# A causal mask moved from TensorE matmuls to a GpSimd select, in the first attention of a decoder layer

## The chip, the cores and the metric

One NeuronCore of a Trainium2 chip runs the whole layer in one launch. The metric is the device time of one execution in microseconds (us); the profile is of one execution, and its span runs from the first to the last instruction of the program.

## The reference

Input `x` is (2, 256, 128), all in float32. The layer is three residual blocks:

```
x = x + attn(layernorm(x))            # 16 heads of 8, q = rope(x Wq), k = v = layernorm(rope(x Wkv))
x = x + cross(layernorm(x), ctx)      # one head of 128, ctx has 512 rows
x = x + ffn(layernorm(x))             # ffn = plain 16-head attention, then 8 experts of 512, two of them weighted
```

The first attention splits the 256 positions at 192. Queries 0 to 191 see the keys 0 to 191, all of them. Queries 192 to 255 see the keys 0 to 191 and, causally, the keys 192 to their own position. So the only entries that must be kept out lie in the last 64 keys: key k from 192 on is seen by query q only where q >= k. The attention inside `ffn`, called the second attention here, has no mask at all, the same number of heads and of the same size.

## The kernel before, in words

Both attentions run through one function, `attention(a)`, with a = 1 for the masked one and a = 2 for the plain one. Its work is cut into eight steps i (0 to 7, `NG = 8`); a step is four heads of one batch (`GH = 4`). The engines' programs are written out by hand, each in its own order, with semaphores between them; nothing is reordered by a planner.

What one step takes, engine by engine:

- TensorE `scores(i, n)`, n = 0 to 3 (L1127): query-major scores into the two banks of `SA`, used for nothing but the row maxima. In the first attention the queries below 128 read 384 of 512 columns, and for the others a small mask matmul (L1103) fills the last 64 keys first.
- VectorE `maxima` (L731): two reductions behind the first pair of scores, two behind the second. In the first attention a `free_keys` (L859) stands between the two pairs of steps 2 to 5; it turns a mask of the later cross attention from float32 into bytes, SBUF to SBUF.
- GpSimd `max_parts(a, i)` (L376, L378): two short operations that split the maxima in a high and a low part.
- TensorE `max_T(i)` (L1135, L1138): queries and maxima into `PM`; ScalarE copies that to `qm` (L477).
- TensorE `scores_T(i, p)`, p = 0 and 1 (L1159): key-major scores of two heads each, the maximum already subtracted, into `ST[:, p]`. Each of its matmuls contracts over 26 rows that start at row 32 j for head j. In the first attention each `scores_T(i, p)` first writes the mask with two matmuls of an identity by a table of 0 and -1e30 (L1150), for the keys 128 to 255 of its two heads, and the scores are added on top.
- ScalarE `exponentials(i, p)` (L491): `pt[:, i % 2]` from `ST[:, p]`.
- TensorE `values(i, kb)` (L1179): the probabilities times the values, into `OT`; the values carry a column of ones, so the sum of the probabilities comes with it. ScalarE copies `OT` to `ots`.

TensorE's order in the middle of the attention is, for i from 1 to 5: `scores(i + 2, 0 and 1)`, `scores_T(i, 0 and 1)`, `max_T(i + 1)`, `scores(i + 2, 2 and 3)`, `values(i - 1)`. After that come `scores_T(6)`, `max_T(7)`, the transposes of the first results (`out_T`, L1191), `values(5)`, `scores_T(7, 0)`, `output_T`, `scores_T(7, 1)`, the projection of batch 0 and `values(6)`. `values(i)` waits for both exponentials of its step, for the values' tile `vp`, and for the copy of `OT` of the step before. GpSimd does nothing in the first attention but `max_parts`; behind it come the normalisations of the next blocks (`inv_std`).

Of the kernel before, what the change touches and what calls it, by code (L numbers as in the profile page):

```python
# [16 lines left out]
ALU = mybir.AluOpType  # L17
# [8 lines left out]
P = 128  # L26
B, SEQ, D = 2, 256, 128
T = B * SEQ
NBLK = T // P
HALVES = SEQ // P  # L30
H = 16
DH = D // H
LAT = 64
CTXL = SEQ - LAT
# [9 lines left out]
GH = 4  # L44
NG = B * H // GH
# [33 lines left out]
def decoder_layer(nc, x, ctx_in, xmask, const, mask_rows, w_attn, w_ffn, rows, cols, w1, w2, b2, out):  # L79
    with ExitStack() as stack:  # L80
        def sb(name, shape, dt=F32):
            return stack.enter_context(nc.sbuf_tensor(name, shape, dt))
# [9 lines left out]
        def sem(name):  # L92
            if name not in sems:
                sems[name] = stack.enter_context(nc.semaphore(name))
            return sems[name]
# [51 lines left out]
        pt = sb("pt", [P, 2, GH, HALVES, SEQ])  # L147
# [53 lines left out]
        def heads_of(t, b):  # L201
            return t[:, b, :, :].rearrange("p q (h d) -> p q h d", d=DH)
# [21 lines left out]
        def of_batch(b):  # L224

            return slice(b * HALVES, (b + 1) * HALVES), slice(b * SEQ, (b + 1) * SEQ)
# [10 lines left out]
        def values_of(b):  # L237

            return vp[:, :, b * H:(b + 1) * H, 0:DH]
# [10 lines left out]
        for a in (1, 2):  # L250
            for i in range(1, NG):
                kz_uses[a, i] = 1 + sum(j % NKZ == i % NKZ for _, j in kz_uses)
# [94 lines left out]
        def _(pool):  # L347
# [10 lines left out]
            def inv_std(stats, ready, at=slice(0, NBLK), b=0):  # L358

                pool.wait_ge(sem(stats), b + 1)  # L360
                pool.tensor_scalar(veps[:, at], mv[:, at, 1], EPS, None, ALU.add).then_inc(sem(ready), 1)  # L361
                pool.wait_ge(sem(ready), 2 * b + 1)
                pool.tensor_tensor(rstd[:, at], veps[:, at], neghalf[:, at], ALU.pow).then_inc(sem(ready), 1)  # L363

            def max_parts(a, i):

                u = i % 2
                s = sem(f"msplit{a}")
                m = mx[:, u, :].rearrange("p (j q) -> p q j", q=HALVES)
                zero = zeros[:, :].rearrange("p (j q) -> p q j", q=HALVES)  # L370

                def part(n):
                    return mparts[:, u, :, :].rearrange("p q (j r) -> p q j r", r=GROW)[:, :, :, PROD + n]

                pool.wait_ge(sem(f"max{a}"), (i + 1) * GH)
                pool.tensor_tensor(part(0), m, zero, ALU.add).then_inc(s, 1)  # L376
                pool.wait_ge(s, i + 1)
                pool.tensor_tensor(part(1), m, part(0).bitcast(F32), ALU.subtract).then_inc(sem(f"mparts{a}"), 1)  # L378
# [12 lines left out]
            def query_low(b):  # L391

                tokens = of_batch(b)[1]
                pool.wait_ge(sem("qhi1"), b + 1)
                pool.tensor_tensor(qhl[:, 1, tokens], qf[:, tokens], qhl[:, 0, tokens].bitcast(F32), ALU.subtract).then_inc(
                    sem("qlo1"), 1)

            def key_values(b):

                pool.wait_ge(sem("kv1"), b + 1)  # L400
                pool.tensor_copy(values_of(b), heads_of(kvr, b)).then_inc(sem("vp1"), 1)
# [15 lines left out]
            key_values(0)  # L417
            query_low(1)
            key_values(1)
            for i in range(NG):  # L420
                max_parts(1, i)
            for b in range(B):
                inv_std("stats1", "rstd1", of_batch(b)[0], b)
            inv_std("statsf", "rstdf", of_batch(0)[0], 0)
# [620 lines left out]
        def _(pe):  # L1045
# [44 lines left out]
            def attention(a):  # L1090
# [51 lines left out]
                def scores_T_begin(i, p):  # L1142

                    if p == 0:
                        pe.wait_ge(sem(f"qm{a}"), i + 1)
                    if i:
                        pe.wait_ge(sem(f"exp{a}"), i * 2 + p - 1)
                    if a == 1:
                        for jj in range(2):
                            mm(ST[:, p, jj * T + SEQ:(jj + 1) * T], identb[:, :], masks[:, M_ST:M_END], start=True, stop=True,  # L1150
                               skip_group_check=True)

                def scores_T_half(i, p, kb):

                    b, g = i // GH, i % GH
                    for jj in range(2):
                        j = 2 * p + jj
                        rows = slice(j * GROW, j * GROW + LIVE)
                        last = mm(ST[:, p, (jj * HALVES + kb) * SEQ:(jj * HALVES + kb + 1) * SEQ],  # L1159
                                  qk[rows, b, g, 1, kb * P:(kb + 1) * P], qm[rows, i % 2, :],  # L1160
                                  start=a == 2, stop=True, skip_group_check=a == 1)
                    if kb == HALVES - 1:
                        last.then_inc(sem(f"st{a}"), 1)

                def scores_T(i, p):

                    scores_T_begin(i, p)
                    for kb in range(HALVES):
                        scores_T_half(i, p, kb)

                def values(i, kb):

                    if kb == 0:
                        pe.wait_ge(sem(f"exp{a}"), 2 * i + 2)
                        pe.wait_ge(sem(f"vp{a}"), i // GH + 1)
                        if i:
                            pe.wait_ge(sem(f"ots{a}"), i)
                    for j in range(GH):
                        last = mm(OT[j * VROW:(j + 1) * VROW, 0:SEQ], vp[:, kb, i * GH + j, :], pt[:, i % 2, j, kb, :],  # L1179
                                  start=kb == 0, stop=kb == HALVES - 1, tile_position=(0, j * VROW))  # L1180
                    if kb == HALVES - 1:
                        last.then_inc(sem(f"pv{a}"), 1)
# [69 lines left out]
                for i in range(1, NG - 2):  # L1252
                    scores(i + 2, 0)
                    scores(i + 2, 1)
                    scores_T(i, 0)
                    scores_T(i, 1)
                    max_T(i + 1)
                    scores(i + 2, 2)
                    scores(i + 2, 3)
                    values(i - 1, 0)  # L1260
                    values(i - 1, 1)
# [4 lines left out]
                out_T(0)  # L1266
                out_T(1)
                values(NG - 3, 0)
                values(NG - 3, 1)
                scores_T(NG - 1, 0)  # L1270
# [26 lines left out]
            for b in range(B):  # L1297
                pe.wait_ge(sem("actT0"), b + 1)
                for n in range(b * HALVES, (b + 1) * HALVES):
                    last = mm(ST[:, 1, n * 2 * D:(n + 1) * 2 * D], actT[:, n * P:(n + 1) * P], wa[:, A_KV:A_KV + 2 * D],  # L1300
                              start=True, stop=True)
                last.then_inc(sem("kv_proj"), 1)
                for n, w in enumerate((A_Q, A_QR)):
                    last = mm(ST[:, 0, b * T + n * SEQ:b * T + (n + 1) * SEQ], wa[:, w:w + D], actT[:, of_batch(b)[1]],
                              start=True, stop=True)
# [170 lines left out]
            for fb in range(FB):  # L1476
                c = slice(F + fb * D, F + (fb + 1) * D)
                pe.wait_ge(sem("hlo"), (E - 1) * FB + fb + 1)
                for b in range(B):
# [3 lines left out]
                    last = mm(last_bank[b], wlo[:, 1, c], hhi[:, fb, tokens], start=False, stop=fb == FB - 1)  # L1483
# [78 lines left out]
```

## Time and profile before

| what | value |
|---|---|
| device time, 3 runs | 198.73, 196.74, 198.52 us; median 198.52 us |
| profiled execution | 197.32 us, of which the span is 195.5 us |
| TensorE busy, mean granted clock | 166.0 us (85%), 0.971 of full speed |
| VectorE busy | 130.5 us (67%) |
| ScalarE busy | 111.3 us (57%) |
| GpSimd busy | 57.9 us (30%) |

The first attention's steps lie at about 33 to 67 us of the span, the second's at about 105 to 130 us. A busy share is an average over stages with different limits, and TensorE's matmuls are pipelined, so that one matmul's duration is longer than the distance to the next: distances between starts tell the rate. "Idle before" an operation, with an arrow, names who ended the wait.

### The profile page before, as it was taken

What the parts mean: (1) busy time and instruction counts of PE and PEld (TensorE: products, weight loads), DVE (VectorE), ACT (ScalarE), POOL (GpSimd) and SP (SyncE); (2) the same over time, 40 slices, a digit from 0 to 9 for tenths busy, and PEclk for the clock granted to TensorE, in tenths of its full rate; (3) what the DMA queues carried; (4) which work ended last, traced back from release to release, by engine and by line L of the source; (5) the groups of instructions that cost most, each with busy time, mean ns of one, the idle gap of its engine ahead of it and who ended that gap; (6) DMA issues with size and microseconds to landing.
All of it is one profiled execution on the core that took longest, in us unless ns stands there. A gap on an engine that the chain in (4) does not pass through costs nothing.

```text
span 195.5 us, 3392 instructions
## 1 busy us (share of the span) xinstructions
PE 166.0 (85%) x1164; PEld 114.5 (59%) x1164; DVE 130.5 (67%) x315; ACT 111.3 (57%) x191; POOL 57.9 (30%) x96
## 2 busy tenths in 40 slices
PE   0497889999999977788889999968998999999950
PEld 0285566556555537476555555636965777777830
DVE  0558697765562365768768785266667977877885
ACT  3733663466766525471256788912938788887700
POOL 7331220100000101101315103111007956567533
PEclk9999999999999996999999999999699999999995
DMA  5995011110000000001104230000003554432201
GB/s 181 329 281 198 8 32 30 30 34 16 0 3 0 3 0 0 0 0 27 35 15 132 66 92 0 3 0 0 3 0 120 151 160 134 136 107 57 55 2 54
DMA packets 12276, 12.20 MB, mean 62 GB/s; under 512 B 1266, under 2 KB 9052, under 8 KB 12260
## 3 DMA queue, kind: packets, MB, share of 16 engines
q1 hardware_dynamic: 10752, 10.26, 18.2%
q10 hardware_dynamic: 1508, 1.73, 2.7%
q8 instruction: 9, 0.15, 0.4%
q14 instruction: 7, 0.06, 0.1%
HBM read 10.34 MB, written 0.28 MB: 54 GB/s over the span
## 4 chain that ended last, share of the span: by engine, by line
PE 48%; DVE 20%; issue 9%; POOL 9%; ACT 9%; DMA 2%; POOLq 0%; DVEq 0%; ACTq 0%
PE OT L1179 7%; PE SA L1127 7%; PE ST L1159 5%; DVE mx L731 5%; POOL wlo L410 3%; PE ST L1150 2%; DMA x<-x_dram 2%; PE PM L1135 2%; PE ST L1349 2%; POOL kres L443 2%; ACT qk L502 2%; PE ST L1413 2%; ACT pt L600 2%; POOL rstd L363 1%; PE SA L1059 1%
## 5 line engine op out<-in xcount | busy, mean ns | idle before, releaser
L731 DVE TENSOR_REDUCE mx<-SA 128x2 f32<-128x512 f32 (+1 forms) x64 | 39.4, 656 | 13.9 <-PE SA L1127 12.8
L491 ACT ACTIVATE pt<-ST 128x1024 f32<-128x1024 f32 x32 | 32.7, 1026 | 10.8 <-PE ST L1159 10.8
L971 DVE TENSOR_TENSOR hlo<-ST,hhi 128x512 fp32r<-128x512 f32 x32 | 21.9, 691 | 7.0 <-ACT ST L664 5.7
L1127 PE MATMUL SA<-kz,qk 128*128 128x512 f32 (+1 forms) x56 | 22.1, 450 | 0.5
L664 ACT ACTIVATE ST<-ST,colp 128x512 f32<-128x512 f32 x32 | 20.0, 656 | 0.6 <-PE ST L1415 0.6
L376 POOL TENSOR_TENSOR mparts<-mx,zeros 128x8 fp32r<-128x8 f32 x16 | 3.4, 212 | 49.3 <-DVE mx L731 49.3
L1179 PE MATMUL OT<-pt,vp 128*32 128x256 f32 x256 | 17.1, 385 | 0.0
L408 POOL TENSOR_TENSOR wlo<-wraw,whi 128x512 fp32r<-128x512 f32 x8 | 10.3, 1291 | 21.5 <-ACT whi L561 21.5
L1413 PE MATMUL ST<-xhi,whi 128*128 128x512 f32 (+1 forms) x36 | 15.1, 419 | 1.9 <-POOL wlo L410 1.3
L663 ACT ACTIVATE hhi<-ST,colp 128x512 fp32r<-128x512 f32 x16 | 11.0, 688 | 7.1 <-PE SA L1424 7.1
L361 POOL TENSOR_SCALAR veps<-mv 128x2 f32<-128x2 f32 x10 | 2.2, 219 | 40.9 <-DVE mv L698 27.8
L1127 PEld LDWEIGHTS SA<-kz,qk 128*128 128x128 f32 x56 | 9.9, 191 | 7.4 <-issue 4.2
L1415 PE MATMUL ST<-xhi,wlo 128*128 128x512 f32 (+1 forms) x36 | 13.9, 386 | 0.0
L1414 PE MATMUL ST<-xlo,whi 128*128 128x512 f32 (+1 forms) x36 | 13.9, 385 | 0.0
L1159 PE MATMUL ST<-qm,qk 26*128 26x256 f32 x128 | 12.8, 328 | 0.7 <-ACT qm L477 0.7
L1159 PEld LDWEIGHTS ST<-qm,qk 26*128 26x128 f32 x128 | 7.7, 183 | 7.0 <-issue 6.0
L968 DVE CAST hhi<-ST 128x512 fp32r<-128x512 f32 x16 | 10.9, 681 | 1.0 <-ACT ST L664 1.0
L1424 PE MATMUL SA<-hhi,wlo 128*128 128x512 f32 x28 | 10.9, 391 | 0.0
L1422 PE MATMUL SA<-hhi,whi 128*128 128x512 f32 x28 | 10.9, 390 | 0.0
L1423 PE MATMUL SA<-hlo,whi 128*128 128x512 f32 x28 | 10.9, 390 | 0.0
L1413 PEld LDWEIGHTS ST<-xhi,whi 128*128 128x128 f32 x36 | 7.4, 207 | 5.8 <-issue 2.9
L410 POOL TENSOR_TENSOR wlo<-wraw,whi 128x512 fp32r<-128x512 f32 x8 | 10.3, 1290 | 1.7 <-ACT whi L561 1.7
(261 smaller groups left out, 356.6 us busy)
## 6 DMA issues: line engine op xcount, KB each, us to landing
wraw<-w_dram SPq DMA_DIRECT2D x16, 256.0 KB, 3.1
qres<-scr_comb SPq DMA_DIRECT2D x8, 256.0 KB, 3.2
kz<-qk SPq DMA_DIRECT2D x56, 24.0 KB
xm<-xmask_dram SPq DMA_DIRECT2D x1, 1024.0 KB, 7.3
cst<-const_dram SPq DMA_DIRECT2D x1, 520.0 KB, 7.1
cx<-ctx_in_dram ACTq DMA_DIRECT2D x1, 512.0 KB, 9.5
rw<-rows_dram ACTq DMA_DIRECT2D x1, 460.0 KB, 8.5
cst<-const_dram ACTq DMA_DIRECT2D x1, 384.0 KB, 7.5
```

What stands on the lines that cost most here:

```text
L410: last = pool.tensor_tensor(wlo[:, 1 - u, F:2 * F], wraw[:, u, F:2 * F], whi[:, 1 - u, F:2 * F].bitcast(F32), ALU.subtract)
L491: act.activation(pt[:, i % 2, 2 * p:2 * p + 2, :, :].rearrange("p j k q -> p (j k q)"), ST[:, p, :], ACT.Exp, scale=1.0 if a == 1 else flo ...
L663: act.activation(hhi[:, fb, :], hidden_bank(fb), ACT.Gelu, bias=bias)
L664: act.activation(hidden_bank(fb), hidden_bank(fb), ACT.Gelu, bias=bias).then_inc(sem("gelu"), 1)
L731: dve.tensor_reduce(at[:, n, :] if i == 0 else at[:, 2 * pair:2 * pair + 2, q], SA[:, n % 2, :].rearrange("p (j k) -> p j k", j=2)[:, :, 0 ...
L971: dve.tensor_tensor(hlo[:, fb, :], hidden_bank(fb), hhi[:, fb, :].bitcast(F32), ALU.subtract).then_inc(sem("hlo"), 1)
L1127: last = mm(SA[:, n % 2, :].rearrange("p (j k) -> p j k", j=2)[:, :, 0:keys], qk[:, b, g, 0, q * P:(q + 1) * P], kz[:, i % NKZ, 2 * pair:2 ...
L1159: last = mm(ST[:, p, (jj * HALVES + kb) * SEQ:(jj * HALVES + kb + 1) * SEQ], qk[rows, b, g, 1, kb * P:(kb + 1) * P], qm[rows, i % 2, :], s ...
L1179: last = mm(OT[j * VROW:(j + 1) * VROW, 0:SEQ], vp[:, kb, i * GH + j, :], pt[:, i % 2, j, kb, :], start=kb == 0, stop=kb == HALVES - 1, ti ...
L1413: mm(bank, whi[:, s, c], xhi[:, tokens], start=True, stop=False)
L1414: mm(bank, whi[:, s, c], xlo[:, tokens], start=False, stop=False)
L1415: last = mm(bank, wlo[:, s, c], xhi[:, tokens], start=False, stop=True)
```

## The change

In steps 0 to 6 of the first attention `scores_T` no longer writes the mask (28 of the 32 matmuls of L1150 go), and its score matmuls start their banks themselves. The exponential then runs over unmasked scores, and GpSimd sets the barred entries of `pt` to zero afterwards: one `affine_select` for a step, in place, over 64 partitions (the keys 192 to 255) by 4 heads by 256 queries. It keeps an entry where q - 192 - (partition within the 64) >= 0. It waits for both exponentials of its step, and stands in GpSimd's order behind the `max_parts` of two steps later. `values(i, 0)` gets one more wait, for the select of its step. Step 7 keeps its mask matmuls. The numbering of GpSimd's queue afterwards: `max_parts` 0, 1, 2, select 0, `max_parts` 3, select 1, and so on to `max_parts` 7, select 5, select 6.

```
+            def causal(i, last, count):
+                late = pt[LAT:P, i % 2, :, HALVES - 1, :]
+                pool.wait_ge(sem(last), count)
+                pool.wait_ge(sem("exp1"), 2 * i + 2)
+                pool.affine_select(late, late, [[0, GH], [1, SEQ]], ALU.is_ge, 0.0, base=-CTXL, channel_multiplier=-1).then_inc(
+                    sem("causal"), 1)
+                pool.wait_ge(sem("causal"), i + 1)
+
             for i in range(NG):
                 max_parts(1, i)
+                if i > 1:
+                    causal(i - 2, "mparts1", i + 1)
+            causal(NG - 2, "mparts1", NG)
...
-                    if a == 1:
+                    if a == 1 and i == NG - 1:
                         for jj in range(2):
                             mm(ST[:, p, jj * T + SEQ:(jj + 1) * T], identb[:, :], masks[:, M_ST:M_END], start=True, stop=True,
                                skip_group_check=True)
...
-                                  start=a == 2, stop=True, skip_group_check=a == 1)
+                                  start=(a, i) != (1, NG - 1), stop=True, skip_group_check=(a, i) == (1, NG - 1))
...
                         pe.wait_ge(sem(f"exp{a}"), 2 * i + 2)
+                        if a == 1 and i < NG - 1:
+                            pe.wait_ge(sem("causal"), i + 1)
```

## Rows read from the trace of the kernel before

**Rows 1.** Page, part 4: shares of the chain that ended last.
```profile
PE 48%; DVE 20%; issue 9%; POOL 9%; ACT 9%; DMA 2%; POOLq 0%; DVEq 0%; ACTq 0%
```

**Rows 2.** Chain in order of time, first attention: start us, us, what.
```profile
43.74 0.43 PE ST L1159 x4
45.38 1.00 PE OT L1179 x16
```

**Rows 3.** Timeline, TensorE, one step of the first attention: start, us, line.
```profile
42.13 0.62 PE L1127 MATMUL SA<-kz,qk 128*128 128x384 f32 x2
42.59 0.39 PE L1150 MATMUL ST<-masks,identb 128*128 128x256 bf16 x2
42.91 0.50 PE L1159 MATMUL ST<-qm,qk 26*128 26x256 f32 x4
...
44.10 0.39 PE L1135 MATMUL PM<-qk,csr 128*128 128x256 f32 x1
...
44.50 0.23 PE L1103 MATMUL SA<-masks,identb 128*128 128x128 bf16 x1
...
45.31 1.07 PE L1179 MATMUL OT<-pt,vp 128*32 128x256 f32 x16
46.31 0.62 PE L1127 MATMUL SA<-kz,qk 128*128 128x384 f32 x2
```

**Rows 4.** Timeline, TensorE, one step of the second attention.
```profile
111.03 0.73 PE L1127 MATMUL SA<-kz,qk 128*128 128x512 f32 x2
111.69 0.52 PE L1159 MATMUL ST<-qm,qk 26*128 26x256 f32 x8
112.14 0.39 PE L1135 MATMUL PM<-qk,csr 128*128 128x256 f32 x1
...
114.35 0.73 PE L1127 MATMUL SA<-kz,qk 128*128 128x512 f32 x2
```

**Rows 5.** Timeline, VectorE, around steps 2 and 4.
```profile
33.23 1.28 DVE L731 TENSOR_REDUCE mx<-SA 128x2 f32<-128x512 f32 x2
35.51 1.02 DVE L731 TENSOR_REDUCE mx<-SA 128x2 f32<-128x384 f32 x2 [1.00 <-PE SA L1127]
...
43.55 0.42 DVE L859 TENSOR_SCALAR free_key<-xm 128x512 uint8<-128x512 f32 x1
45.05 1.29 DVE L731 TENSOR_REDUCE mx<-SA 128x2 f32<-128x512 f32 x2 [1.09 <-PE SA L1127]
```

**Rows 6.** Timeline, TensorE, step 6: its masks and the product behind it.
```profile
58.83 0.39 PE L1150 MATMUL ST<-masks,identb 128*128 128x256 bf16 x2
...
60.34 0.38 PE L1135 MATMUL PM<-qk,csr 128*128 128x256 f32 x1
```

**Rows 7.** Timeline, GpSimd, one step of the first attention.
```profile
46.42 0.21 POOL L376 TENSOR_TENSOR mparts<-mx,zeros 128x8 fp32r<-128x8 f32 x1 [3.67 <-DVE mx L731]
46.71 0.22 POOL L378 TENSOR_TENSOR mparts<-mx,mparts 128x8 fp32r<-128x8 f32 x1
```

**Rows 8.** GpSimd's groups by line and shape: busy us, mean ns.
```profile
L408 POOL TENSOR_TENSOR wlo<-wraw,whi 128x512 fp32r<-128x512 f32 x8 | 10.3, 1291 | 21.5 <-ACT whi L561 21.5
...
L355 POOL MEMSET kz<- 128x1024 f32 x1 | 1.0, 958 | 0.0
```

**Rows 9.** Timelines of GpSimd and VectorE: one copy, twice, and its neighbour.
```profile
22.06 0.63 POOL L401 COPY vp<-kvr 128x256 f32<-128x256 f32 x1
27.92 0.40 POOL L401 COPY vp<-kvr 128x256 f32<-128x256 f32 x1 [1.96 <-DVE kvr L841]
...
22.01 0.42 DVE L826 TENSOR_TENSOR qf<-qf,rope 128x256 f32<-128x256 f32 x1
```

**Rows 10.** Timeline, ScalarE, step 2 of the first attention.
```profile
43.46 1.03 ACT L491 ACTIVATE pt<-ST 128x1024 f32<-128x1024 f32 x1 [0.80 <-PE ST L1159]
44.69 0.39 ACT L477 ACTIVATE qm<-PM 128x256 fp32r<-128x256 f32 x1 [0.21 <-PE PM L1138]
```

**Rows 11.** Stretches of time: engines' busy us, then granted clock (PEclk), DMA.
```profile
76.00:78.00 2.00, 2.00 (x11) 2.00 (x11) 0.89 (x5) 0.60 (x1) 0.35 (x1) 0.50 0.00 0
```

## The prediction

> **What bounds the kernel now.** I read the shares of the chain that ended last first: TensorE holds 48% of it, and transfers only 2% [rows 1], so nothing later waits for an absolute time and a microsecond won in the first attention should arrive at the end. Next the chain in order of time inside that attention: from score product to value product it names TensorE alone [rows 2]. So the stage is bound by TensorE's own order, and the question is what a step costs there. The timeline gives it as distances between starts [rows 3]: two score matmuls 42.13 to 42.59 (0.46 us), then masks and transposed scores to 44.10 (1.51), `max_T` to 44.50 (0.40), two masked score matmuls to 45.31 (0.81), values to 46.31 (1.00). Sum 4.18 us. The reader is to see that VectorE sits idle 1.09 us in this step [rows 5], and that ScalarE's four operations (two exponentials of 1.03, two copies of 0.39) come to 2.84 of 4.18 us [rows 10].
>
> **What is removed.** Each pair of mask matmuls takes 0.32 us from its start to the start of the scores behind it (42.59 to 42.91) [rows 3]. Two pairs in a step make 0.64. But there is more in it. In the 1.51 us, the rest, 0.87, goes to two times four score matmuls. The second attention runs the same eight matmuls without masks between them, and there all eight take 0.45 us (111.69 to 112.14) [rows 4]. They contract over 26 rows that start at four different multiples of 32, two for p = 0 and two for p = 1; with the masks gone, I read this as the two halves running side by side. So the 1.51 us fall to 0.45. Against that, the score pair in front hands over worse: 0.66 us for 512 columns ahead of 26-row matmuls [rows 4], against 0.46 us for 384 columns ahead of a mask [rows 3]. I take 0.55, between the two. The new step is 0.55 + 0.45 + 0.40 + 0.81 + 1.00 = 3.21 us, against the second attention's 3.32 (111.03 to 114.35) [rows 4]. The gain per step is 0.97, with bounds of 0.86 and 1.06.
>
> Steps 1 to 5 give it in full: 5 x 0.97 = 4.85. In step 0 VectorE sets the pace: it is free at 33.23 + 1.28 = 34.51 and gets its next scores at 35.51 [rows 5], so at most 1.0 can go, and the two mask pairs alone give 0.64; I take 0.80. In step 6 masks and scores take 58.83 to 60.34, 1.51 us [rows 6]; the same calculation gives 0.97, but `max_T(7)` then comes as early as its maxima are split, and I take 0.85. Sum 6.5 us, if nothing else is late. What is next: ScalarE with 2.84 of 3.21 us, and VectorE with 2 reductions of 1.29 together, 2 of 1.02 together and 0.42 for `free_key`, 2.73 of 3.21 [rows 5]. Both still fit.
>
> **What is added on GpSimd.** Seven selects of 64 partitions by 1024 elements. No row shows this operation. Bounds: a memset of 1024 elements, which reads nothing, 0.96 us; a two-input operation on 512 elements 1.29 us, so 2.58 for 1024 [rows 8]. Between them lies the one-input copy of 256 elements, 0.40 us [rows 9]; with some 0.2 us fixed, as the operations on 8 elements show (0.21) [rows 7], it is 0.2 us for 256, or 1.0 for 1024. A select reads one input and makes its condition by counting, so the copy is nearest; I take D = 1.2 us and keep 0.96 to 2.58.
>
> Its place: a select may start when the `max_parts` of two steps later are done, at 46.71 + 0.22 = 46.93, that is 1.62 us after the start of the values (45.31) [rows 3, 7]. The values that need it start 3.21 us after those in the new step. Cover 1.59 us, less two hand-overs of about 0.08 each (as 46.42 + 0.21 to 46.71 [rows 7]): 1.43. With D = 1.2 the select is hidden by 0.23. Above that the price is soft: the select hangs on scores from before the preceding values, so a wait is shared by two steps. Two periods are 3.21 (values to the end of the next step's scores) + 1.62 + 0.16 + D, one is 2.49 + D/2. It comes back to 4.18 only at D = 3.4. Queued behind the select on GpSimd is the next `max_parts` alone; it is due a period later, and fits while D is below 2.5. The added wait on TensorE holds back `scores` and `scores_T` of the following step, which are queued behind the values.
>
> **What it meets on VectorE.** In steps 3 to 5 a `free_key` lies between the two pairs of reductions, just where a select will be running. It does 512 float32 elements in 0.42 us, while the reductions need 0.65 for as many [rows 5], so it runs in a faster mode than they do. The only row of a GpSimd read beside a VectorE operation with two SBUF inputs is the copy at 22.06: 0.63 us, against 0.40 alone; the neighbour began at 22.01 and ran 0.42 us [rows 9]. The copy's delay of 0.23 is as if it had started only when the neighbour was nearly through.
>
> The Trainium skill states the rule that fits and speaks against this change ("SBUF — State Buffer", Who interferes with whom): VectorE in a two-port mode and GpSimd share one pair of ports, whoever starts first holds it for its whole instruction, and the other blocks. The trace agrees as far as the copy goes; it shows no two-port operation beside GpSimd. By the rule the sum is the one below, without it 6.5 us.
>
> I take it that `free_key` waits for the select. Then one select follows another, in those three steps, by D + 0.42 (`free_key`) + 1.29 (two reductions) + 0.67 (hand-over, two splits, hand-over: 0.08 + 0.51 + 0.08) = D + 2.38 [rows 5, 7]. With D = 1.2 this is 3.58, or 0.37 over the step, three times 1.1 us. Of that 0.23 goes into the cover; but in step 1 the reductions behind `free_key` would have come some 0.2 sooner than in the steps after it, which takes it back. I subtract 1.1: a gain of 5.4 us.
>
> **The sum.** The profiled execution has 197.32 us, 195.5 of span and 1.8 around it; the sum makes it 191.9. The median of the three runs is 198.52, 1.2 above the profiled one; the gain is in a stage and not in a share, so I take it off the median: 198.5 - 5.4 = 193.1.
>
> **Rivals.**
> - *No port conflict, or the shortest select* (D = 0.96: 3.34 per step, three times 0.13, within the cover). All 6.5 us arrive: 192.0. For it: no row shows a two-port operation blocked. Against it: the copy's 0.63.
> - *The halves don't overlap.* Then only 0.64 a step goes, 7 x 0.64 = 4.5 us; the period is 3.54, the cover grows by 0.33, and the select is hidden even behind `free_key` (3.58): 194.0. For it: the two attentions differ in more than masks; against it: every step of the second has its eight in about 0.45.
> - *A select at half the memset's rate*, some 2 x 0.96 = 1.9 us. Then one follows another by 4.28, 1.07 over the step, three times 3.2, and the cover is short by 0.47: the gain is 6.5 - 3.7 = 2.8, or 195.7. For it: a condition and a choice per element are two operations. The Trainium skill ("GPSIMD Engine Reference", 7. Performance pitfalls for Q7 kernels) puts a body that compares and selects at 2.03 cycles an element, 1.03 if unrolled; as an estimate from that page, 1024 elements would take 1.7 us at 1.2 GHz.
> - *A select at the two-input price*, 2.58 us, with the port conflict: 4.96 per step, 1.75 x 3 = 5.3, and 1.15 short of cover: nothing is left, 198.5. Without the conflict the period is 3.78, and 3 us are left.
> - *Slower: the select becomes the bound.* If it works element by element in software and takes 3.3 us, a quarter above the dearest row, the three steps with `free_key` take 5.68 instead of 4.18 (+4.5 us), the others 4.1 (no gain), and only steps 0 and 6 give 1.6: +2.9, or 201.4. It decides from D = 2.6 on. For it: no row excludes it. Against it: all GpSimd rows on wide operands lie between memset and two inputs.
>
> The stretch at half clock behind this stage (76 to 78 us, granted 0.50 [rows 11]) may shift when everything in front of it moves by 5 us; that is up to 1 us either way, and I put it into the range.
>
> **How the numbers follow.** Forecast, 193.1: 0.45. No conflict: 0.15. No overlap: 0.10. Half rate: 0.15. Two-input price: 0.06. Slower: 0.09. About 1%, 2 us, is what a measurement of this kernel can tell from no change. The first three are faster by more; of the half rate (gain 2.8, with 1 us either way) I count two thirds. That gives 0.80 faster, 0.11 within 1%, 0.09 slower. The range begins at the lowest run less the full gain, 196.7 - 6.5 = 190.2, and reaches up to just under the case in which nothing is left, 198.0.
>
> **What the changed profile would show.** The 28 matmuls of L1150 are down to 4. The eight transposed score matmuls of a step stand in one row of about 0.45 us. The value products of the first attention lie about 3.2 us apart, and 3.6 in the three steps with `free_key`; the select shows as a GpSimd group of 7 with a mean near 1.2 us, and `free_key` starts as it ends, or is itself lengthened. If values wait for GpSimd in every step, D is above 1.43. Wrong would be the forecast above all through D, which enters three times in a row, and through the overlap of the halves.

## The result: 6.1 us faster

The changed kernel takes 191.49 us (median of 4 runs, 190.63 to 192.86), the kernel before, over the 4 runs of its own beside it, 197.63 (196.48 to 198.73). The ratio is 0.9696, with a 95% interval from 0.9605 to 0.9788. Over six further runs it is 0.9664 (0.9626 to 0.9701). The forecast was 193.1, in a range from 190.2 to 198.0.

For what follows I use one length that doesn't depend on the rest of the program: the stage, from the first transposed score matmul of step 0 (with its mask, where it has one) to the start of the values of step 7. It is 66.80 - 33.53 = 33.27 us before and 61.19 - 34.09 = 27.10 us after. The stage gives 6.17 us, and the medians of the whole differ by 6.1. The stage repeats well: a second profile of the changed kernel has 27.12 us, while the whole time of one kernel moves by 2 us from run to run.

Part 1 of the page after, and the first line of its part 4 (busy us and share by engine; shares of the chain that ended last, before: [rows 1]):

```profile
PE 161.4 (84%) x1136; PEld 112.3 (59%) x1136; DVE 131.7 (69%) x315; ACT 110.5 (58%) x191; POOL 65.2 (34%) x103
...
PE 47%; DVE 23%; POOL 10%; issue 10%; ACT 7%; DMA 2%; POOLq 0%; DVEq 0%; ACTq 0%
```

GpSimd has 7.3 us more work and 7 instructions more, TensorE 28 instructions less. The timeline of TensorE after (start, us, line; here line numbers are 12 to 14 higher), answering to [rows 3]:

```profile
40.06 1.07 PE L1193 MATMUL OT<-pt,vp 128*32 128x256 f32 x16
41.06 0.62 PE L1139 MATMUL SA<-kz,qk 128*128 128x384 f32 x2
41.62 0.51 PE L1171 MATMUL ST<-qm,qk 26*128 26x256 f32 x8
42.06 0.39 PE L1147 MATMUL PM<-qk,csr 128*128 128x256 f32 x1
...
42.46 0.23 PE L1115 MATMUL SA<-masks,identb 128*128 128x128 bf16 x1
...
43.26 1.07 PE L1193 MATMUL OT<-pt,vp 128*32 128x256 f32 x16
44.26 0.69 PE L1139 MATMUL SA<-kz,qk 128*128 128x384 f32 x2
44.87 0.51 PE L1171 MATMUL ST<-qm,qk 26*128 26x256 f32 x8
...
46.51 1.07 PE L1193 MATMUL OT<-pt,vp 128*32 128x256 f32 x16
```

The eight transposed score matmuls stand in one row and take 0.44 us (41.62 to 42.06), where two pairs of masks and two sets of four took 1.51. The step is 1.00 + 0.56 + 0.44 + 0.40 + 0.80 = 3.20 us, from 4.18. In the next one the front pair takes 0.61 instead of 0.56, and the step is 3.25: this is where the select is felt.

How many transposed score matmuls are under way in the first 0.1 us of a row, before and then after (stretch, TensorE busy us with this line alone, number, granted clock, DMA):

```profile
42.89:43.01 0.12, 0.10 (x2) 1.00 0.00 0
...
41.60:41.72 0.12, 0.10 (x4) 1.00 0.10 26
```

Before the change two start together; after it four do. The third of them is the first of p = 1, as its weight load carries the wait that stands at the head of p = 1. It starts at 41.63 us, ahead of the second two of p = 0 (41.84), which come before it in the program.

GpSimd after: the select's group (busy us, mean ns), which no row of before had,

```profile
L425 POOL TENSOR_SCALAR_AFFINE_SELECT pt<-pt 64x1024 f32<-64x1024 f32 x7 | 7.4, 1061 | 1.5 <-ACT pt L503 1.1
```

and its first three in the timeline:

```profile
38.64 1.07 POOL L425 TENSOR_SCALAR_AFFINE_SELECT pt<-pt 64x1024 f32<-64x1024 f32 x1
...
41.91 1.06 POOL L425 TENSOR_SCALAR_AFFINE_SELECT pt<-pt 64x1024 f32<-64x1024 f32 x1
...
45.17 1.06 POOL L425 TENSOR_SCALAR_AFFINE_SELECT pt<-pt 64x1024 f32<-64x1024 f32 x1
```

VectorE after, at the same time, answering to [rows 5]:

```profile
39.00 0.99 DVE L871 TENSOR_SCALAR free_key<-xm 128x512 uint8<-128x512 f32 x1
39.91 1.27 DVE L743 TENSOR_REDUCE mx<-SA 128x2 f32<-128x512 f32 x2
...
42.48 0.77 DVE L871 TENSOR_SCALAR free_key<-xm 128x512 uint8<-128x512 f32 x1
43.17 1.27 DVE L743 TENSOR_REDUCE mx<-SA 128x2 f32<-128x512 f32 x2
```

`free_key` takes 0.99 and 0.77 instead of 0.42 us. The first select ends at 38.64 + 1.07 = 39.71 and the first `free_key` at 39.99; the second select ends at 42.97 and the second `free_key` at 43.25. Each ends 0.28 us behind the select, whenever it began. The values of step 0 start at 40.06, 0.35 after their select, those of step 1 at 43.26, 0.29 after theirs. No value product waits for GpSimd: where one does, in an experiment below, it starts 0.10 us behind its select.

### The profile page after: what moved, and what is told of

It is laid out like the page before. It is cut to its first block, busy times and chain, and to the rows that moved or that the text cites. A ratio compares the mean times of both kernels' runs of the same rounds, so it can differ in the third digit from the quotient of the medians.

```text
span 191.1 us, 3363 instructions
## 1 busy us (share of the span) xinstructions
PE 161.4 (84%) x1136; PEld 112.3 (59%) x1136; DVE 131.7 (69%) x315; ACT 110.5 (58%) x191; POOL 65.2 (34%) x103
## 4 chain that ended last, share of the span: by engine, by line
PE 47%; DVE 23%; POOL 10%; issue 10%; ACT 7%; DMA 2%; POOLq 0%; DVEq 0%; ACTq 0%
PE SA L1139 7%; PE OT L1193 7%; DVE mx L743 6%; PE ST L1171 4%; POOL wlo L410 3%; PE PM L1147 2%; DMA x<-x_dram 2%; POOL kres L455 2%; PE ST L1427 2%; POOL rstd L363 2%; DVE qk L865 2%; PE SA L1071 2%; PE ST L1429 2%; PE ST L1428 2%; PE PM L1063 1%
## 5 line engine op out<-in xcount | busy, mean ns | idle before, releaser
L1427 PE MATMUL ST<-xhi,whi 128*128 128x512 f32 (+1 forms) x36 | 15.6, 432 | 1.8 <-POOL wlo L410 1.4
L1427 PEld LDWEIGHTS ST<-xhi,whi 128*128 128x128 f32 x36 | 7.9, 219 | 5.8 <-issue 2.6
L1193 PEld LDWEIGHTS OT<-pt,vp 128*32 128x32 f32 x256 | 6.8, 109 | 6.2 <-ACT pt L503 2.2
L1171 PE MATMUL ST<-qm,qk 26*128 26x256 f32 x128 | 9.5, 327 | 0.9 <-ACT qm L489 0.9
```

Source lines behind the costliest of these rows:

```text
L1427: mm(bank, whi[:, s, c], xhi[:, tokens], start=True, stop=False)
```

## Experiments

**Theory.** The gain has two parts on TensorE: the mask matmuls' own time, and the two halves of the transposed scores, which run side by side once no mask stands between them. The select is hidden; its only price is `free_key`, which waits for it, and through it the reductions. **Rivals:** the halves don't overlap; the select or its wait sets the pace of the steps; `free_key` is lengthened by its place in VectorE's queue and not by the select.

**The select taken away**, so that nothing masks steps 0 to 6.

```
-                if i > 1:
-                    causal(i - 2, "mparts1", i + 1)
-            causal(NG - 2, "mparts1", NG)
...
-                        if a == 1 and i < NG - 1:
-                            pe.wait_ge(sem("causal"), i + 1)
```

> The changed kernel without its seven selects and without the wait of the values for them; nothing masks steps 0 to 6 any more. Stage time here is from the first transposed score matmul of step 0 to the start of the values of step 7: 33.27 us before, 27.10 us changed. Theory (select hidden behind TensorE's order, but for the free_key that waits for it): the value products come 3.20 us apart throughout, free_key takes 0.42 again, and the stage is shorter by 0.1 to 0.3, about 26.9. Rival (the select sets the pace of the steps): the stage shrinks by 1 us or more.

Measured: stage 60.26 - 33.33 = 26.93 us, 0.17 less than with the selects; 189.79 us in one run. TensorE's values, and one `free_key`:

```profile
39.31 1.07 PE L1188 MATMUL OT<-pt,vp 128*32 128x256 f32 x16
...
42.51 1.07 PE L1188 MATMUL OT<-pt,vp 128*32 128x256 f32 x16
...
45.71 1.07 PE L1188 MATMUL OT<-pt,vp 128*32 128x256 f32 x16
```

```profile
41.73 0.42 DVE L868 TENSOR_SCALAR free_key<-xm 128x512 uint8<-128x512 f32 x1
```

Steps of 3.20 throughout, `free_key` 0.42. All seven selects with their waits cost 0.17 us: the rival with the pace set by GpSimd falls. `free_key` stands in the same place of VectorE's queue as in the changed kernel, so its place alone doesn't lengthen it.

**The masks moved together, nothing removed** (kernel before).

```
                 def scores_T_begin(i, p):
+                    if a == 1 and i < NG - 1 and p == 1:
+                        return
                     if p == 0:
                         pe.wait_ge(sem(f"qm{a}"), i + 1)
+                    for pp in (0, 1) if a == 1 and i < NG - 1 else (p,):
+                        scores_T_mask(i, pp)
+
+                def scores_T_mask(i, p):
                     if i:
                         pe.wait_ge(sem(f"exp{a}"), i * 2 + p - 1)
                     if a == 1:
```

> The kernel before with one thing moved: in steps 0 to 6 all four mask matmuls of a step are written ahead of its eight transposed score matmuls, so that the two halves stand side by side; no select, nothing removed. Theory (about a third of the change's gain is the two halves running side by side once no mask separates them): the eight take 0.45 us, the four masks about 0.53, a step 0.46 + 0.53 + 0.45 + 0.40 + 0.81 + 1.00 = 3.65 instead of 4.18; the stage falls by about 3.7 us to 29.6, the time by as much. Rival (the halves don't overlap; what the change gained lies in the mask matmuls alone): step 4.1 or more, time within 0.7 us of before.

Measured: stage 62.97 - 33.38 = 29.59 us; 193.80 us (192.42 to 195.14, 4 runs) against 197.37 before, ratio 0.9820 (0.9732 to 0.9908): a gain, between 1.8 and 5.3 us. TensorE's step:

```profile
39.93 1.07 PE L1186 MATMUL OT<-pt,vp 128*32 128x256 f32 x16
...
41.39 0.61 PE L1157 MATMUL ST<-masks,identb 128*128 128x256 bf16 x4
41.93 0.51 PE L1166 MATMUL ST<-qm,qk 26*128 26x256 f32 x8
42.37 0.39 PE L1135 MATMUL PM<-qk,csr 128*128 128x256 f32 x1
...
43.58 1.07 PE L1186 MATMUL OT<-pt,vp 128*32 128x256 f32 x16
```

The four masks still stand there, 0.54 us to the next start, and the eight score matmuls behind them take 0.44 instead of 0.87. The step is 3.65 instead of 4.18. Of these 0.53 us, 0.43 come from the score matmuls and 0.10 from the masks, of which four in a row take 0.54 where two pairs took 0.64. So 3.68 of the stage's 6.17 us come from the order alone, without GpSimd, and the masks' removal is worth the other 2.5. The rival in which the halves don't overlap falls.

**Masks and select both**, the added half of the change alone: the masks stand in all steps again.

```
-                    if a == 1 and i == NG - 1:
+                    if a == 1:
...
-                                  start=(a, i) != (1, NG - 1), stop=True, skip_group_check=(a, i) == (1, NG - 1))
+                                  start=a == 2, stop=True, skip_group_check=a == 1)
```

> The mask matmuls stay in all steps and the select is made as well, with its wait: the added half of the change alone. Theory (select of 1.06 us with a cover of 1.62 + 2.56 - 1.62 = 2.4 us in a step of 4.18): values 4.18 us apart as before, stage 33.3; free_key lengthened to 0.8 to 1.0 but covered by VectorE's 1.09 us of idle time. Rival (the select or its wait costs by itself): the stage is longer than 33.27 by 0.3 us or more.

Measured: stage 66.86 - 33.58 = 33.28 us, as before; 196.32 us in one run. Values and a `free_key`:

```profile
45.36 1.07 PE L1193 MATMUL OT<-pt,vp 128*32 128x256 f32 x16
...
49.54 1.07 PE L1193 MATMUL OT<-pt,vp 128*32 128x256 f32 x16
```

```profile
43.61 0.68 DVE L871 TENSOR_SCALAR free_key<-xm 128x512 uint8<-128x512 f32 x1
```

Steps of 4.18, although `free_key` takes 0.68 to 0.99: in the slower step VectorE's idle time covers the delay whole. In a step of 4.18 us select and wait cost nothing.

**`free_key` out of the select's way.**

```
-                    if a == 1 and i - 2 < NBLK:
-                        free_keys(i - 2)
                     maxima(i, heads=range(2, GH))
+                    if a == 1 and i - 2 < NBLK:
+                        free_keys(i - 2)
```

> The changed kernel with free_key moved behind the second pair of reductions of its step, where no select runs. Theory (free_key waits for the select, through the port pair that VectorE and GpSimd share, and this is what makes two steps 3.25 and 3.27 instead of 3.20): free_key 0.42 in all four, the steps 3.20, selects 3.20 apart, stage shorter by 0.1 to 0.2, about 26.9 to 27.0. Rival (free_key is lengthened by something else, as by being behind in VectorE's queue): its duration stays at 0.8 to 1.0 in the new place.

Measured: stage 61.41 - 34.40 = 27.01 us; 191.88 us (190.16 to 192.03, 4 runs), ratio 0.9672 (0.9585 to 0.9758). VectorE, GpSimd and TensorE in the same step:

```profile
41.35 0.42 DVE L871 TENSOR_SCALAR free_key<-xm 128x512 uint8<-128x512 f32 x1
```

```profile
42.20 1.06 POOL L425 TENSOR_SCALAR_AFFINE_SELECT pt<-pt 64x1024 f32<-64x1024 f32 x1
```

```profile
43.59 1.07 PE L1193 MATMUL OT<-pt,vp 128*32 128x256 f32 x16
...
46.79 1.07 PE L1193 MATMUL OT<-pt,vp 128*32 128x256 f32 x16
```

`free_key` is at 0.42 in all four, the steps at 3.20. So it was the select beside it that lengthened it. In the program `free_key` waits only for its input's transfer, not for GpSimd. The price of this in the changed kernel is 27.10 - 27.01 = 0.09 us, just under the expected 0.1 to 0.2 and too little to show in the whole time. In its new place `free_key` meets the first split, which takes 0.25 to 0.32 us beside it instead of 0.21: the conflict holds up GpSimd too.

**Every select twice**, with `free_key` where it is.

```
-                pool.affine_select(late, late, ...).then_inc(sem("causal"), 1)
-                pool.wait_ge(sem("causal"), i + 1)
+                for n in range(2):
+                    pool.affine_select(late, late, ...).then_inc(sem("causal"), 1)
+                    pool.wait_ge(sem("causal"), 2 * i + n + 1)
...
-                            pe.wait_ge(sem("causal"), i + 1)
+                            pe.wait_ge(sem("causal"), 2 * i + 2)
```

> The changed kernel with every select made twice in a row (the second changes nothing), each with its own wait, so that the select costs 2 x 1.06 + 0.08 = 2.2 us. free_key stays where a select runs. Theory (free_key waits for the one select that holds the ports and gets them before the second): free_key 0.8 to 1.0 as in the changed kernel, the second select begins some 0.3 later, values late by about 1 us in every other step, stage 30 to 30.5. Rival (free_key waits until GpSimd is done with both): free_key about 2 us, three intervals between selects longer by 1.1 than the 3.27 of the changed kernel, stage 31 or more. Rival (the select is not near the path at all): stage 27.1.

Measured: stage 64.03 - 33.91 = 30.12 us; 193.66 us in one run. The first `free_key` that meets a select, and the pair of selects that it meets:

```profile
38.83 0.99 DVE L872 TENSOR_SCALAR free_key<-xm 128x512 uint8<-128x512 f32 x1
```

```profile
38.47 2.27 POOL L426 TENSOR_SCALAR_AFFINE_SELECT pt<-pt 64x1024 f32<-64x1024 f32 x2
```

`free_key` ends at 39.82, some 0.29 behind the first select (38.47 + 1.06 = 39.53) and 0.92 ahead of the second's end. It waits for one instruction, not for the engine. The pair takes 2.27 us here and 2.19 where no `free_key` waits between its two selects: the second select is held for 0.08 us, not for the 0.3 that I had put down.

**Every select twice, and `free_key` behind the second reductions**: both edits above together.

> Every select twice, and free_key behind the second reductions, where it meets no select. Measured with one select: a select starts 1.81 us after the values of two steps before its own, the step is 3.20, so the cover is 1.39 less a hand-over. Theory (a wait is shared by two steps): with 2.2 us the values of steps 0, 2 and 4 wait 0.9 to 1.0 us each and those between not at all, the mean period is (3.20 + 1.81 + 2.2 + 0.07) / 2 = 3.64, stage 29.7. Rival (each step pays what the select lacks of cover, 0.9): period 4.1, stage 31.5 or more.

Measured: stage 63.54 - 33.72 = 29.82 us; 193.32 us in one run. The values of steps 0 to 4 on TensorE, with the idle time ahead of them:

```profile
40.70 1.07 PE L1194 MATMUL OT<-pt,vp 128*32 128x256 f32 x16 [0.91 <-issue]
...
43.89 1.07 PE L1194 MATMUL OT<-pt,vp 128*32 128x256 f32 x16
...
47.99 1.07 PE L1194 MATMUL OT<-pt,vp 128*32 128x256 f32 x16 [0.83 <-issue]
...
51.19 1.07 PE L1194 MATMUL OT<-pt,vp 128*32 128x256 f32 x16
...
55.24 1.07 PE L1194 MATMUL OT<-pt,vp 128*32 128x256 f32 x16 [0.78 <-issue]
```

A wait in every other step. While TensorE waits, VectorE and GpSimd go on with the scores that were queued ahead of the values, so that the next select is early. The mean period is (55.24 - 40.70) / 4 = 3.64. The trace calls these waits "issue", but they are the select's: the pairs end at 40.60, 47.89 and 55.14, and each time the values start 0.10 us later. The first wait is as long as expected (0.9 to 1.0), the others are shorter, and step 5 has one of 0.31 us that wasn't expected.

**The select in step 7 too.** The masks go altogether, `causal(NG - 1, "mparts1", NG)` stands at the end, and the last values wait for it.

> The changed kernel with the select in step 7 too: no mask matmul left in the transposed scores, one more select at the end of GpSimd's part, the last values wait for it. Theory (in the tail the select has no cover: the values of step 7 follow their exponentials at once, and GpSimd's next work, the norm of the block, is queued behind the select): the addition that the batch's norm needs comes 0.6 us sooner, but its reciprocal root begins 0.3 to 0.5 later; from the first transposed score matmul of step 0 to that root's start 27.2 us in the changed kernel, 27.6 to 27.7 here. Rival (the mask matmuls of step 7 are on the path and the select is hidden again): 26.6.

Measured: 191.76 us in one run. GpSimd's end of the stage:

```profile
60.89 1.06 POOL L425 TENSOR_SCALAR_AFFINE_SELECT pt<-pt 64x1024 f32<-64x1024 f32 x1 [2.50 <-ACT pt L504]
62.04 0.22 POOL L361 TENSOR_SCALAR veps<-mv 128x2 f32<-128x2 f32 x1
62.34 0.72 POOL L363 TENSOR_TENSOR rstd<-veps,neghalf 128x2 f32<-128x2 f32 x1
```

and TensorE's last values:

```profile
62.05 1.07 PE L1190 MATMUL OT<-pt,vp 128*32 128x256 f32 x16 [0.80 <-POOL pt L425]
```

From the first transposed score matmul (34.51) to the root it is 27.83 us, against 61.32 - 34.09 = 27.23 in the changed kernel: 0.60 later, where 0.4 to 0.5 was expected. The addition ahead of it came only 0.34 sooner (59.71 - 34.51 = 25.20 against 25.54), not 0.6, as the projection now waits 0.31 us for a copy on ScalarE. In the tail the select is on the path twice, for the last values and, by GpSimd's order, for the norm. The run also shows four transposed score matmuls with no mask beside them: step 7's first four take 0.43 us (57.55 to 57.98), as they did among masks. So four at two row offsets take as long as eight at four, and what the smaller rows cost is not the change from mask to scores.

**The mask left out of the query-major scores too**, on top of the later `free_key`: the branch of `scores_begin` that writes it (L1115 in the changed kernel) goes, and the score matmuls start their banks themselves.

> The changed kernel with free_key behind the second reductions, and with the mask left out of the query-major scores too: the maxima are then taken over all keys, which any upper bound of a row allows, and two more mask matmuls of a step go. Theory (a small matmul of another type between two score matmuls costs its hand-over as well as its columns, and TensorE still sets the pace): the second score pair 0.68 to 0.72 instead of 0.80, the step about 3.10, stage 26.3 to 26.5. Rival (VectorE's reductions set the pace of the second pair, as in the second attention, where the same pair without masks takes 0.72 to 0.81): 0.75 or more, stage 26.8 or more.

Measured: stage 61.05 - 34.82 = 26.23 us; 191.40 us (191.33 to 192.22, 4 runs), ratio 0.9693 (0.9627 to 0.9759). TensorE:

```profile
42.97 0.69 PE L1133 MATMUL SA<-kz,qk 128*128 128x512 f32 x2
43.62 1.07 PE L1187 MATMUL OT<-pt,vp 128*32 128x256 f32 x16
...
46.68 1.07 PE L1187 MATMUL OT<-pt,vp 128*32 128x256 f32 x16
```

The second pair takes 0.65 us instead of 0.80 and the step is 3.02 to 3.06: more was gained than expected, so that VectorE does not yet set the pace. The stage is 0.87 shorter than the changed kernel's, of which 0.09 belongs to the later `free_key`. To see whether it arrives, both were measured again, six runs each.

> The changed kernel once more, beside the next one on the same chip, to compare the two. Stage 27.10 us as before. The time moves from one execution to another with the stretches at half clock; from the four runs so far a median between 190.6 and 192.9.

> The version with free_key behind the second reductions and no mask in the query-major scores, with a stage of 26.23 us. Theory (a gain in the stage arrives at the end, as nothing later waits for an absolute time): median 0.9 us under the changed kernel's of the same set of runs. Rival (stretches at half clock behind the stage take it back): no difference.

Measured: the changed kernel 190.56 us (190.10 to 191.87, 6 runs), ratio to before 0.9664 (0.9626 to 0.9701), stage 27.12; the other 189.96 us (189.21 to 191.37, 6 runs), ratio 0.9642 (0.9604 to 0.9680), stage 26.25. The medians differ by 0.6 us in the expected direction, but the ranges overlap: the stage's 0.87 us is shown, its arrival in the whole time is not settled.

## Why the prediction was right, and where its size was off

- *TensorE binds, and the gain is 0.97 us a step.* Right. The step fell from 4.18 to 3.20 (forecast 3.21), and the values of steps 0 to 4 lie 12.92 us apart instead of 16.70, 3.78 against 4 x 0.97. The head of the stage, up to the values of step 0, gave 7.60 - 5.97 = 1.63 (forecast 0.80 + 0.97), step 6 gave 0.77 (0.85), the tail nothing.
- *The two halves run side by side.* Right: eight matmuls take 0.44 us where two sets of four took 0.87, also with the masks in place and only their order changed. That is 0.43 of the 0.98 us a step.
- *The select takes 1.2 us and is hidden.* It takes 1.06, and no value product waits for it. One-input copy and memset were the rows to go by; the price from two inputs was far off. The estimate from the Trainium skill's page for a body that compares and selects without unrolling, 1.7 us ("GPSIMD Engine Reference", 7. Performance pitfalls for Q7 kernels), does not hold for this operation: 1.06 us for 1024 elements is nearer to an estimate from the page's unrolled figure, 1.03 cycles an element at 1.2 GHz or 0.9 us.
- *`free_key` waits for the select.* Right; the select taken away and the later `free_key` show it. The Trainium skill's rule of the shared ports ("SBUF — State Buffer", Who interferes with whom) agrees with this: 0.99 us beside a select, 0.42 elsewhere, and the wait lasts for one instruction and not for two in a row. The prediction called the copy the only row of a GpSimd read beside a VectorE operation with two SBUF inputs. The trace before has another, and in it VectorE is the one that is held (the last row is the same operation alone):

```profile
16.37 0.73 POOL L395 TENSOR_TENSOR qhl<-qf,qhl 128x256 fp32r<-128x256 f32 x1 [1.63 <-ACT qhl L477]
...
16.48 0.67 DVE L834 TENSOR_TENSOR knewt<-krstd 128x32 f32<-128x32 f32 x1
...
26.08 0.19 DVE L834 TENSOR_TENSOR knewt<-krstd 128x32 f32<-128x32 f32 x1
```

  The multiplication, with both inputs in SBUF, takes 0.67 us instead of 0.19 and ends at 17.15, only 0.05 behind GpSimd's operation (17.10).
- *The step that failed is the price of this wait, the term of 1.1 us.* It measured 0.09 us, and all selects with their waits cost 0.17. Of the 1.1, 3 x 0.14 = 0.4 us is D, taken as 1.2.

  I had one select follow another by D + 0.42 + 1.29 + 0.67. With the measured D = 1.06 the sum is 3.44; it was 3.27 (38.64 to 41.91). I had `free_key` do its whole 0.42 us after the select, but the reductions began 0.20 after the select's end (39.71 to 39.91); the hand-over behind them took 0.16 instead of 0.08 (41.18 to 41.34). Some 0.14 us of `free_key` seem to have passed before it was held, as 0.42 alone against 0.28 behind the select suggests; the multiplication above gives the same 0.14 (0.19 against 0.05).

  What remains, 0.07 over the step, was no wait of the values, as I had it: they still had some 0.18 us to spare (0.28 behind the select, less 0.10). It shows in the front pair of scores, which waits for the late reductions (0.61 instead of 0.56). They end at 44.44, and the weights of the pair are loaded only at 44.69, in 0.43 us against 0.30 with the later `free_key`:

```profile
44.26 0.43 PEld L1139 LDWEIGHTS SA<-kz,qk 128*128 128x128 f32 x2 [0.41 <-issue]
```

  Without this term the forecast would have been a gain of 6.5; the stage gave 6.17. So TensorE's terms were some 0.2 too high (6.5 against 6.17 + 0.09) and the wait 1.0 too high, and the two errors partly cancel. By its size the result lies nearer to the rival without a port conflict, whose gain was 6.5, but the conflict is there: only its price is small.
- *A wait is shared by two steps.* Right: with 2.2 us of select the period is 3.64, by 2.49 + D/2 it would be 3.59.
- *What carries over.* The stage's 6.17 us arrived as 6.1. That the two agree so closely is luck: the interval of the ratio spans 4.2 to 7.8 us, and the second measurement gives 6.6. Of the 1.6 us between forecast and result, 0.7 is the gain (6.1 against 5.4), and 0.9 is that the median of the kernel before is 197.6 with one run more, not 198.5.
- *The half clock.* It differed between the two profiled executions, but that the change moved it isn't shown. Before, the granted clock was 0.50 at 76 to 78 us [rows 11] and 0.57 at 136 to 140. After, it was 0.77 at 20 to 25 us, ahead of the changed work, and low for longer at the entry of the experts (stretches, granted clock in the third column from the end):

```profile
126.00:130.00 4.00, 3.53 (x16) 3.00 (x15) 2.72 (x10) 0.66 (x2) 0.93 (x2) 0.50 0.00 0
130.00:134.00 4.00, 4.00 (x19) 3.87 (x19) 1.79 (x11) 1.80 (x4) 0.00 (x0) 0.50 0.00 0
```

  The second profile of the changed kernel has no early stretch (1.00 at 20 to 25 us) but the late one too (0.50 at 126 to 134). The spans of the two executions differ by 4.4 us (195.5 to 191.1), 1.8 less than the stage gave. Of this, 0.56 lies ahead of the stage, which begins at 34.09 instead of 33.53, and 1.2 behind it. Both fit the low stretches; no run isolates them. The four executions of the changed kernel have spans of 191.1, 190.0, 189.4 and 188.8 us at mean granted clocks of 0.951, 0.970, 0.970 and 0.978.

## What to carry to other kernels

Before a matmul is costed by its own duration, see what it stands between: a full-height matmul among short ones that could run side by side costs the overlap too, and putting such matmuls together is worth trying before any work is moved to another engine. If the trace holds the same code elsewhere without the operation, that stretch is the best price list. A new wait is judged by its cover, from the moment its releaser can start to the moment the waiting work is due, and in a pipeline of two steps a wait is shared between them.

## What the runs showed of the hardware

- An `affine_select` in place over 64 partitions by 1024 float32 elements took 1.06 us on GpSimd, near a memset of 1024 elements (0.96) [rows 8].
- A VectorE operation held by a GpSimd one ends sooner behind it than its own length: `free_key` 0.28 to 0.29 us, though it takes 0.42 alone, and a multiplication 0.05, though it takes 0.19. Of two selects in a row, the second waiting for the first's end, `free_key` is held by the one that it meets only; a second one behind it lost 0.08 us.
- Eight matmuls of 26 rows at four row offsets took 0.44 us; four of them, at two offsets, 0.43 to 0.44 among masks and 0.43 without.
- Two mask matmuls of 128 columns among two score matmuls of 512 cost 0.15 us (0.80 to 0.65).
